# Low halves of the projections by TensorE and ScalarE, the front part reordered, and causal rows of maxima by DMA

## What was changed

- Switch layers, `projections`: for seven of the eight pairs of heads the low half is no longer VectorE's subtraction. TensorE adds minus the stored high half to the bank that holds the result, by a matmul with a negative identity in 16 bits, and ScalarE copies the rest out. The units use three PSUM banks instead of two. The eighth pair keeps VectorE.
- The second matmul of `gates_pe` has one bank instead of two, since the other is now used by the projections.
- The projections and their stores stand earlier in the fixed order of each engine: three pairs ahead of the third group of choices, and the last pair ahead of the last two parts of the mixing.
- Head 0's pieces use four banks instead of two, and ScalarE waits for the stores of the last projections bank by bank instead of all ahead of the first copy.
- Causal layer: the kind "row" is gone from TensorE and ScalarE; SyncE moves the maxima to row 64 of `q_b` by four small transfers for each chunk of 512 queries.

```diff
@@ -208,7 +208,7 @@
                 pool.wait_ge(sem["consts"], past["consts"] + 8)
-                for m, v in ((ident, 1.0), (ident16, 1.0), (big_ident, MAX_UNIT)):
+                for m, v in ((ident, 1.0), (minus16, -1.0), (big_ident, MAX_UNIT)):
                     pool.affine_select(out=m[:, :], in_=m[:, :], compare_op=ALU.not_equal, fill=v, base=0,
...
@@ -394,7 +394,9 @@
                               start=True, stop=True).then_inc(sem["gate_ready"], 1)
-                    pe.matmul(psum[:, 2 + n % 2, 0:2 * P], xn_t[:, n * P:(n + 1) * P],
+                    if n >= 1:
+                        pe.wait_ge(sem["gate_kept"], past["gate_kept"] + 2 * n)
+                    pe.matmul(psum[:, 2, 0:2 * P], xn_t[:, n * P:(n + 1) * P],
                               w_t[:, FS:FS + 2, :].rearrange("p b c -> p (b c)"),
...
@@ -544,10 +546,11 @@
                 load(1)
+                store_qk(1)
+                store_qk(2)
                 for s in range(2):
...
                 load_qk(0)
-                store_qk(1)
                 store_mix(1)
...
@@ -555,26 +558,25 @@
                 store_values(1)
-                store_qk(2)
-                store_mix(2)
                 store_experts(6)
                 store_experts(7)
+                store_qk(3)
+                store_qk(4)
+                store_mix(2)
                 load(4)
...
                 store_values(3)
-                store_qk(3)
+                store_qk(5)
+                store_qk(6)
                 store_mix(3)
...
                 store_values(5)
-                store_qk(4)
-                store_qk(5)
+                store_qk(7)
                 store_values(6)
                 store_values(7)
-                store_qk(6)
-                store_qk(7)
             return gates_pe, gates_act, gates_dve, experts_lo, mix_pe, mix_act, mix_dve, moves
...
@@ -590,6 +592,9 @@
             START = 2
+            BY_PE = 7
+            ring = [psum[:, 6, :], psum[:, 7, :], psum[:, 3, :]]
+            banks0 = [psum[:, 6, :], psum[:, 7, :], psum[:, 0, :], psum[:, 1, :]]
             folds = [T // 2, T // 4, T // 8]
...
@@ -723,21 +728,33 @@
                     def projections(j):
+                        def subtract_hi(u):
+                            g, c = u // NCH, u % NCH
+                            pe.wait_ge(sem["qk_hi"], past["qk_hi"] + u + 1)
+                            pe.matmul(ring[u % 3], minus16[:, :], stage[g % 4][0][:, c * QC:(c + 1) * QC], start=False, stop=True,
+                                      skip_group_check=True).then_inc(sem["qk_sub"], 1)
+
                         for w, b in ((0, FQ), (1, FK)):
...
                                 u = (2 * j + w) * NCH + c
-                                if u >= 2:
-                                    pe.wait_ge(sem["qk_lo"], past["qk_lo"] + u - 1)
-                                pe.matmul(work[u % 2], w_t[:, b + j, :], xn_t[:, c * QC:(c + 1) * QC],
-                                          start=True, stop=True).then_inc(sem["qk_ready"], 1)
+                                if u >= 3:
+                                    pe.wait_ge(sem["qk_lo"], past["qk_lo"] + u - 2)
+                                pe.matmul(ring[u % 3], w_t[:, b + j, :], xn_t[:, c * QC:(c + 1) * QC],
+                                          start=True, stop=True, skip_group_check=True).then_inc(sem["qk_ready"], 1)
+                                if j < BY_PE and (w, c) != (0, 0):
+                                    subtract_hi(u - 1)
+                        if j < BY_PE:
+                            subtract_hi(u)
                     def piece(n, slot, p):
...
                             pe.wait_ge(sem[f"a_loaded{slot}"], past[f"a_loaded{slot}"] + 32 * n + (32 if slot else 64))
-                        if not (first(n) and p < 2):
+                        if not first(n):
                             pe.wait_ge(sem["work_copied"], past["work_copied"] + n * NP + p - 1)
-                        pe.matmul(work[p % 2], q_a[:, slot, i * P:(i + 1) * P], k_a[:, slot, kc * QC:(kc + 1) * QC],
+                        elif p >= 4:
+                            pe.wait_ge(sem["work_copied"], past["work_copied"] + p - 3)
+                        pe.matmul(banks0[p % 4] if first(n) else work[p % 2], q_a[:, slot, i * P:(i + 1) * P], k_a[:, slot, kc * QC:(kc + 1) * QC],
                                   start=True, stop=True).then_inc(sem["work_ready"], 1)
...
@@ -784,27 +801,28 @@
                         projections(1)
+                        projections(2)
                         gates_pe(pe, 2)
...
                         mix_pe(pe, 1)
-                        projections(2)
                         gates_pe(pe, 3)
+                        projections(3)
+                        projections(4)
                         mix_pe(pe, 2)
                         mix_pe(pe, 3)
-                        projections(3)
+                        projections(5)
+                        projections(6)
                         mix_pe(pe, 4)
                         mix_pe(pe, 5)
-                        projections(4)
-                        projections(5)
+                        projections(7)
                         mix_pe(pe, 6)
                         mix_pe(pe, 7)
-                        projections(6)
-                        projections(7)
                         pe.wait_ge(sem["qk_lo"], past["qk_lo"] + NU)
+                        pe.wait_ge(sem["gate_kept"], past["gate_kept"] + 2 * NT)
+                        pe.wait_ge(sem["pv_split"], past["pv_split"] + NT)
                         for p in range(NP):
                             piece(0, 0, p)
-                        pe.wait_ge(sem["gate_kept"], past["gate_kept"] + 2 * NT)
-                        pe.wait_ge(sem["pv_split"], past["pv_split"] + NT)
+                        pe.wait_ge(sem["work_copied"], past["work_copied"] + NP)
                         for i in range(AHEAD):
...
@@ -835,6 +853,11 @@
                     def projections_hi(j):
+                        def keep_lo(u):
+                            g, c = u // NCH, u % NCH
+                            act.wait_ge(sem["qk_sub"], past["qk_sub"] + u + 1)
+                            act.activation(stage[g % 4][1][:, c * QC:(c + 1) * QC], ring[u % 3], ACT.Copy).then_inc(sem["qk_lo"], 1)
+
                         for w in range(2):
...
@@ -842,7 +865,11 @@
                                 act.wait_ge(sem["qk_ready"], past["qk_ready"] + u + 1)
-                                act.activation(stage[g % 4][0][:, c * QC:(c + 1) * QC], work[u % 2], ACT.Copy).then_inc(sem["qk_hi"], 1)
+                                act.activation(stage[g % 4][0][:, c * QC:(c + 1) * QC], ring[u % 3], ACT.Copy).then_inc(sem["qk_hi"], 1)
+                                if j < BY_PE and (w, c) != (0, 0):
+                                    keep_lo(u - 1)
+                        if j < BY_PE:
+                            keep_lo(u)
                     def copy_piece(n, p):
...
@@ -850,7 +877,7 @@
                             act.wait_ge(sem["mx_reduced"], past["mx_reduced"] + n * NG + gr - 1)
-                        act.activation(fold[:, gr % 2, i % 2, kc * QC:(kc + 1) * QC], work[p % 2], ACT.Copy,
+                        act.activation(fold[:, gr % 2, i % 2, kc * QC:(kc + 1) * QC], banks0[p % 4] if first(n) else work[p % 2], ACT.Copy,
                                        scale=1.0 / MAX_UNIT).then_inc(sem["work_copied"], 1)
...
@@ -878,26 +905,29 @@
...
-                        for s in range(1, 4):
-                            act.wait_ge(sem[f"qk_stored{s}"], past[f"qk_stored{s}"] + 32 * 4)
                         for p in range(NP):
+                            if p == 0:
+                                act.wait_ge(sem["qk_stored1"], past["qk_stored1"] + 32 * 4)
+                            if p == 2 * NCH:
+                                act.wait_ge(sem["qk_stored2"], past["qk_stored2"] + 32 * 4)
                             copy_piece(0, p)
+                        act.wait_ge(sem["qk_stored3"], past["qk_stored3"] + 32 * 4)
                         for i in range(AHEAD - 1):
...
@@ -936,7 +966,7 @@
                                 dve.wait_ge(sem["qk_hi"], past["qk_hi"] + u + 1)
-                                dve.tensor_tensor(lo[:, cols], work[u % 2], hi[:, cols], ALU.subtract).then_inc(sem["qk_lo"], 1)
+                                dve.tensor_tensor(lo[:, cols], ring[u % 3], hi[:, cols], ALU.subtract).then_inc(sem["qk_lo"], 1)
                     def maxima(n, gr):
...
@@ -981,28 +1011,21 @@
                         experts_lo(dve, 1)
-                        projections_lo(0)
                         gates_dve(dve, 0)
-                        projections_lo(1)
                         gates_dve(dve, 1)
...
                         mix_dve(dve, 1)
-                        projections_lo(2)
+                        experts_lo(dve, 3)
                         gates_dve(dve, 2)
```

(69 more changed lines are left out.)

## The computation

```python
def _L0_ffn_ref(x, Wq, Wk, Wv, Ws, Wd, Wo):          # switch layer, H = 16 heads, E = 8 experts, top 2
    q = jnp.einsum('btc,hdc->bhtd', x, Wq)
    k = jnp.einsum('btc,hdc->bhtd', x, Wk)
    gate_v = jnp.einsum('btc,hec->bthe', x, Ws)
    w, sel = jax.lax.top_k(gate_v, K)
    mix_v = jnp.einsum('bthk,bthke->bthe', jax.nn.sigmoid(w), jax.nn.one_hot(sel, E, dtype=x.dtype))
    proj_v = jnp.einsum('btc,edc->bted', x, Wv)
    v = jnp.einsum('bthe,bted->bhtd', mix_v, proj_v)
    probs = jax.nn.softmax(jnp.einsum('bhid,bhjd->bhij', q * scale, k), axis=-1)
    attn = jnp.einsum('bhij,bhjd->bihd', probs, v)
    _, sel_o = jax.lax.top_k(jnp.einsum('btc,hec->bthe', x, Wd), K)
    mask_o = jax.nn.one_hot(sel_o, E, dtype=x.dtype).sum(axis=3)
    return jnp.einsum('bthe,bthd,efd->bthf', mask_o, attn, Wo).sum(axis=2)
def _L0_attn_ref(x_q, w_q, w_k, w_v, w_o):            # causal layer: q, k, v of 16 heads, masked softmax
...
x = L0_attn_x_q                                       # (1, 2048, 128) float32
x = x + 0.5 * _L0_ffn_ref(_layernorm(x, axis=-1), ...)
x = x + _L0_attn_ref(_layernorm(x, axis=-1), ...)
x = x + 0.5 * _L0_ffn_ref(_layernorm(x, axis=-1), ...)
...
```

## Baseline

| | before |
|---|---|
| median of 3 runs | 4473.5 us (4471.22 to 4478.32) |
| profiled execution, its time | 4471.11 us |
| profiled execution, its span | 4469.4 us |
| busy: TensorE matmul / VectorE / ScalarE | 86% / 79% / 71% |
| granted TensorE clock, mean | 0.935 |

### Profiler output for the unedited kernel

One profiled execution on the slowest core, in us unless ns is written; L12 is line 12 of the kernel. 1 busy time (PEld: TensorE's weight loads), 2 busy tenths in 40 slices (PEclk: granted clock), 3 DMA queues, 4 the chain that ended last, 5 costly groups with the idle time before them and its releaser, 6 DMA issues. The chain is left out here.

```text
span 4469.4 us, 83785 instructions
## 1 busy us (share of the span) xinstructions
PE 3863.8 (86%) x34059; PEld 2505.0 (56%) x34059; DVE 3520.7 (79%) x4934; ACT 3187.7 (71%) x5230; POOL 69.3 (2%) x47
## 2 busy tenths in 40 slices
PE   3579899999998979999999974699899899999777
PEld 1236566665665656566666662256566565666665
DVE  6668889888988848888888837588888888898565
ACT  2368788887888648888888842588788788887322
POOL 0000000000000000000000000000000000000011
PEclk8779999999999979999999997799999999999888
DMA  4943432324233100000000017723432423323200
GB/s 115 226 128 35 52 36 38 47 34 52 33 41 44 22 20 1 1 1 1 1 1 1 1 57 191 190 31 36 49 37 32 53 33 47 39 32 37 57 1 10
DMA packets 558591, 208.38 MB, mean 47 GB/s; under 512 B 491888, under 2 KB 527856, under 8 KB 558208
## 3 DMA queue, kind: packets, MB, share of 16 engines
q1 hardware_dynamic: 558208, 203.02, 26.9%
HBM read 114.72 MB, written 88.08 MB: 45 GB/s over the span
## 5 line engine op out<-in xcount | busy, mean ns | idle before, releaser
L962 DVE TENSOR_TENSOR prob<-prob 128x1024 f16<-128x1024 f32 x1024 | 1346.2, 1363 | 273.4 <-ACT prob L859 271.0
L853 ACT ACTIVATE fold<-psum 128x512 f16<-128x512 f32 x2048 | 1205.9, 609 | 313.2 <-PE psum L740 286.1
L773 PE MATMUL psum<-vpack,prob 128*128 128x129 f16 x8192 | 1158.3, 223 | 35.1 <-DVE prob L962 32.3
L775 PE MATMUL psum<-vpack,prob 128*128 128x129 f16 x8192 | 1154.1, 222 | 0.0
L859 ACT ACTIVATE prob<-psum 128x1024 f32<-128x1024 f32 x1024 | 1050.2, 1031 | 24.1 <-PE psum L756 24.1
L740 PE MATMUL psum<-qkv 128*128 128x512 f16 x2048 | 816.8, 403 | 168.1 <-DMA qkv<-qk_dram 138.1
L775 PEld LDWEIGHTS psum<-vpack,prob 128*128 128x128 f16 x8192 | 813.3, 99 | 217.4 <-issue 16.6
L773 PEld LDWEIGHTS psum<-vpack,prob 128*128 128x128 bf16 x8192 | 809.0, 99 | 217.6 <-DVE prob L962 94.9
L756 PE MATMUL psum<-qkv 65*128 65x512 f16 x2048 | 792.0, 387 | 0.0
L755 PE MATMUL psum<-qkv 128*128 128x512 f16 x2048 | 788.7, 385 | 2.9 <-ACT prob L859 2.9
L948 DVE TENSOR_TENSOR fold<-fold 128x2048 f16<-128x2048 f16 (+2 forms) x768 | 598.9, 780 | 70.4 <-ACT fold L853 52.9
(11 more groups left out here) (216 smaller groups left out, 4307.7 us busy)
## 6 DMA issues: line engine op xcount, KB each, us to landing
qkv<-qk_dram SPq DMA_DIRECT2D x192, 256.0 KB, 7.0
pv_dram<-arena SPq DMA_DIRECT2D x32, 512.0 KB, 4.3
qk_dram<-fold SPq DMA_DIRECT2D x32, 512.0 KB, 5.2
v_dram<-arena SPq DMA_DIRECT2D x16, 1024.0 KB, 6.6
vpack<-v_dram SPq DMA_DIRECT2D x32, 512.0 KB, 10.4
o_dram<-o_now SPq DMA_DIRECT2D x128, 128.0 KB, 2.1
arena<-o_dram SPq DMA_DIRECT2D x128, 128.0 KB
qk_dram<-qkv SPq DMA_DIRECT2D x16, 512.0 KB, 4.4
```

What stands on the lines that cost most here:

```text
L773: pe.matmul(o_ps[:, b, 0:2 * D + 1], p_hi(i)[:, cols], v, start=kt == 0 and b % 2 == 0, stop=False, skip_group_check=True)
L775: mm = pe.matmul(o_ps[:, b, 0:2 * D + 1], p_lo(i)[:, cols], v, start=False, stop=kt == NT - 1, skip_group_check=True)
L853: act.activation(fold[:, gr % 2, i % 2, kc * QC:(kc + 1) * QC], work[p % 2], ACT.Copy, scale=1.0 / MAX_UNIT).then_inc(sem["work_copied"], 1)
L962: dve.tensor_tensor(p_lo(i), prob[:, i % PB, :], p_hi(i), ALU.subtract).then_inc(sem["lo_done"], 1)
```

## Expected

Transfers were taken to set the pace in the switch layers' fronts and TensorE to be fullest in the causal layer. From 4473.5 us, 40 for two switch layers and 28 for the causal layer gave 4405 us, range 4365 to 4446.

## Measured

Change in run time: -1.5%.

The changed kernel takes 4404.9 us (median of 4 runs, 4398.9 to 4408.5) against 4472.4 before (median of 4); the ratio is 0.9848, 95% interval 0.9829 to 0.9867. The prediction was 4405 us, range 4365 to 4446. The total came out as forecast; several of its steps did not.

A forecast was written before the change was run, and what follows sets the result against it.

The forecast's parts named there:

- The causal layer: Causal layer: row matmuls and their waits hold TensorE 41 us; VectorE and ScalarE take part back, leaving 28 us saved.
- The front parts: Front of each of the two switch layers: 20 us saved a layer, 40 us for two.
- Only the order pays: Switch-layer fronts: last units precede the last mixing, which ends near 245 us; head 0's copies start 17 us earlier than 262.
- I count 3 us: Copies of head 0's pieces, each switch layer: four banks let them run back to back, 38 us for 64; 3 us gained.
- The rate stays as it was: Switch-layer projections: a unit still takes about 1.2 us with its subtraction on TensorE and two ScalarE passes of 0.6 us.
- The low halves: Switch-layer projections: subtraction moves from VectorE to TensorE, ScalarE makes two 0.6 us passes instead of one; no gain counted.
- The way to a slower kernel: Switch-layer transfer queue: last load and small transfers each delayed 20 us, each layer loses 20 us, 4513 us; slower chance 0.05.

## Looking back

### Why the total was right and several of its steps were not

The prediction took 28 us from the causal layer and 20 us from each of the two front parts, 68 us in all, and 67.5 came. They came from the causal rows (30 us), from more PSUM banks and split waits in the front parts (38 us) and from the low halves moved from VectorE to TensorE and ScalarE (14 us), while the new order, from which the forecast took nearly all of its 40 us, cost 14 us.

**The causal layer: right.** It said that the row matmuls and their waits hold TensorE for 41 us, of which 28 stay saved, the rest being taken back by VectorE and ScalarE. With the causal rows alone changed the kernel took 4441.0 us, 30.4 less than the kernel before on that chip (interval 23 to 38 us); in the trace of the whole change the causal layer is 35.3 us shorter, 8.3 of it in its first head. In the pipelined heads 38.9 us of row matmuls and waits on TensorE became 27.0 us. TensorE was 94% busy before and is 93% after, so it still is the fullest engine, and most of what leaves it is saved. No engine waits for the 256 row transfers there, which land in a median of 4.6 us.

**The front parts: 40 us forecast, 34 came, for other reasons than stated.**

- *"Only the order pays."* Wrong: the forecast took the low halves by TensorE and ScalarE to be worth nothing by themselves and the earlier place of the projections to be worth 17 us a layer. The last projection units were moved ahead of the last mixing, and the copies of head 0's pieces did begin earlier, by 19.5 and 23.1 us (forecast 17), right behind a mixing that ended at 241.9 us (forecast 245). But with the old order put back and all else kept, the copies began only 5.4 and 8.0 us later than in the changed kernel, counted from each layer's first gate matmul: the rest of the earlier start is not the order's. And that kernel took 4390.8 us, 14 less than the change (ratios 0.9815 and 0.9848). The order lost what it won, because the copies were no longer the last thing that the first scores wait for.
- *The step left out: row 0 of the first head.* Row 0 is the maxima of the first 512 queries, which the first scores need. The new order puts three sets of stores ahead of the last load and so moves the last value stores back; behind these stand the loads of values and of head 1, and behind those the small transfers of head 0's maxima. All copies were done at 274.2 us and the first scores waited until 289.4; ScalarE idled 17.2 us in the first switch layer and 12.7 in the second. With row 0 issued ahead of those loads and nothing else moved the kernel took 4376.4 us (ratio 0.9788), 27 us less than the change. So it was this row that the first scores waited for, and its place in the queue decided the time. With the row there the new order does pay: the two front parts take 458.9 us in all, against 473.6 with the old order, 14.7 us less.
- *"I count 3 us" for four banks.* Mis-sized. Before, ScalarE waited 0.21 us behind every second copy and the 64 copies took 41.3 us (262.2 to 303.5); with four banks they take 31.46. I took the pitch of back-to-back copies to be their duration of 0.6 us, 38 us for 64; they overlap, at 0.49 us each. So a layer's copies became 9.8 us shorter, not 3. In the changed kernel this gain is lost in the wait for row 0: with two banks for the pieces it took 4401.3 us, no slower (ratio 0.9836, intervals overlap).
- *"The rate stays as it was" for the units, and the third bank left out of the sum.* With the subtraction still on VectorE but three banks instead of two, the last sixteen units took 14.6 us from first to last start instead of 20.7; with half of these sixteen by TensorE and ScalarE they took 17.4 us, so a unit in the new way was slower here than one by VectorE with the same three banks. Three banks for the units, four for the pieces and the split waits gave, in the old order, 0.84% or 38 us for both layers: from 4441.0 us (ratio 0.9931) to 4406.1 us (0.9847). This is the largest single part of the front's gain. How it divides between the banks and the split waits was not run; in the trace about 8 us of the first layer are in the start of the copies, which follows the last unit at the same distance of 8.3 us in both kernels, and 10 in the copies.
- *The low halves.* The prediction gave them nothing of their own. They are worth 14 us in the old order (0.9847 to 0.9815) and 11 in the new one (0.9872 to 0.9848, with intervals that overlap; in the traces the front parts differ by 13.4 and 5.8 us). With VectorE relieved, the mixing starts 17 to 24 us earlier, but its end moves by 6 to 8 us only; in between, from 100 to 240 us, the DMA engines of the changed kernel are busy 0.83 to 1.01 of the time.

So the measured 67.5 us are: causal rows 30, banks and split waits 38, low halves 14, and the new order -14, by the ratios of the runs taken one after the other, each with some 10 us of uncertainty. With all low halves by VectorE the new order cost 11 us (0.9847 to 0.9872). That the sum met the forecast is luck: the banks and split waits gave 38 where 6 were counted, the low halves 14 where nothing was, and the order cost 14 where a gain of 34 (two times 17) was counted.

The way to a slower kernel that the prediction named, the last load delayed in full by the stores put ahead of it, did not come about: the mixing ended 8 us later than before, where 11 were counted (from 233.9 to 245). Its second half did in part: the small transfers behind the loads came late, as row 0 shows.

**Why row 0 landed so late is only partly settled.** A row is four transfers of 128 packets of 2 bytes each. In the first switch layer of the changed kernel these packets begin at 266.4 us, 3.8 us after the issue, as the packets of the loads run out (380 of head 1's 384 have ended by 268.3). By 269.1 us, 960 packets of 2 bytes have begun, 15 sixteenths of the 1024 of the first two rows. The missing sixteenth would be one engine's share of the 16, and four last packets of the loads, slow ones of 2.0 to 2.7 us each, one behind the other, end only at 277.7. "On each SDMA engine descriptors are consumed in ring order", says the Trainium skill, DMA: Bandwidth & Descriptors, section Queues, rings and completion order; by that rule, the trace agrees. But the queue is the smaller part. In the second switch layer the loads' packets have all ended by 2820.5 us and all packets of the first two rows have begun by 2821.2, 6 us after the issue at 2814.9, and yet the slowest of row 0's transfers lands only 21.2 us after its own issue, and ScalarE idles 12.7 us.

What goes with a slow landing is how soon the next row is issued. Behind the loads, row 0's slowest transfer took 24.7 and 21.2 us to land in the changed kernel (first and second switch layer) and 19.3 and 20.6 us with all low halves by VectorE; in both the next row was issued 2.6 us after row 0. It took 7.7 to 14.9 us with two banks for the pieces and in the two kernels with the old order, where the next row was issued 4.6 to 7.8 us later, and 5.4 to 5.8 us where it was not behind the loads and the next row came 10 us later or more (the kernel before, and row 0 ahead of the loads). That rows issued close together slow each other is a reading of these seven kernels; no run changed the spacing alone.

### What to carry to other kernels

When a stretch is made faster, list everything that its first consumer waits for, with the time at which each arrives, and not only the wait that ended last before the change; here a row that used to land while the copies still ran became the last. In a single fixed queue, put a small transfer that gates the next stage ahead of the large ones that are needed later. And where two engines pass results through two banks, an idle gap behind every second instruction, however short (0.21 us here), says that a third or fourth bank may pay: here the banks and split waits gave more (38 us) than moving work between engines (14 us) or reordering it (-14 us), and four banks for the pieces gave nothing where another wait ended later.

### What the runs showed of the chip

TensorE's granted clock during the copies of head 0's pieces differed with the number of banks. The windows view of the kernel before, with two banks, and of the changed one, with four (length; busy us of TensorE matmuls, its weight loads, VectorE, ScalarE and GpSimd with their instructions; granted clock; DMA share; GB/s):

```profile
262.00:302.00 40.00, 33.13 (x61) 6.43 (x61) 21.70 (x31) 33.47 (x62) 0.00 (x0) 0.50 0.33 61
```

```profile
243.00:274.00 31.00, 23.96 (x63) 5.78 (x60) 22.25 (x32) 31.00 (x64) 4.47 (x1) 0.98 0.79 160
```

The changed kernel with two banks for the pieces put back:

```profile
250.00:260.00 10.00, 8.63 (x16) 1.58 (x15) 5.80 (x9) 8.33 (x16) 0.00 (x0) 0.50 0.92 187
```

With two banks the clock is at its lower level (0.50, 1.2 GHz) for all of the stretch, and a piece's matmul takes 606 ns; with four it is at the upper level (2.4 GHz) for nearly all of it (0.98), and the same matmul takes 390 ns. With two banks for the pieces put back in the changed kernel the clock was 0.50 again from 250 us on, with matmuls of 606 to 610 ns, though what TensorE did before is the same there: its mixing ended at 241.9 us too. With the old order, all low halves by VectorE and four banks it was 0.64 in the first 10 us of the copies (255 to 265 us) and 1.00 in the 20 us behind them. So the number of banks decided the clock here; by what the chip goes is not shown.

ScalarE's copies of 128x512 from PSUM have a median duration of 597 ns when they come in pairs, but 64 in a row took 31.46 us, 0.49 us each, though each of these is recorded with 952 ns on average: the duration of one record is not what one more copy costs.
